# Splitting the attention output product in two halves and reordering the work between attention and FFN

**Profiler page.** One profiled execution on the slowest core, in us unless ns is written; L12 is line 12 of the kernel. 1 busy time (PEld: TensorE's weight loads), 2 busy tenths in 40 slices (PEclk: granted clock), 3 DMA queues, 4 the chain that ended last, 5 costly groups with the idle time before them and its releaser, 6 DMA issues.

```text
span 1427.7 us, 18697 instructions
## 1 busy us (share of the span) xinstructions
PE 1172.6 (82%) x6538; PEld 736.9 (52%) x6538; DVE 938.5 (66%) x1823; ACT 678.6 (48%) x1129; POOL 150.7 (11%) x169
## 2 busy tenths in 40 slices
PE   5369898989898988989898989898898889885532
PEld 4124765267635763476436763576347652664431
DVE  5685675757675776567575767577657754444877
ACT  1346245743575346723574357534672367334220
POOL 1600100010001000010001000100001000101445
PEclk9679998999989998999899999999899989997775
DMA  3930333041312142043304132214103320012411
GB/s 80 274 94 5 80 78 86 11 84 34 69 71 49 35 100 73 1 83 72 90 13 83 35 68 72 60 25 101 73 11 73 79 80 2 17 34 93 134 56 59
DMA packets 73580, 94.23 MB, mean 66 GB/s; under 512 B 8424, under 2 KB 64392, under 8 KB 73232
## 3 DMA queue, kind: packets, MB, share of 16 engines
q1 hardware_dynamic: 71728, 85.69, 24.6%
q0 software_dynamic: 1760, 7.34, 1.7%
HBM read 69.51 MB, written 23.10 MB: 65 GB/s over the span
## 4 chain that ended last, share of the span: by engine, by line
PE 55%; DVE 25%; ACT 11%; issue 6%; DMA 2%; POOL 1%; SPq 0%; POOLq 0%; DVEq 0%; ACTq 0%
PE psum L913 9%; PE psum L851 9%; PE psum L837 8%; PE psum L946 6%; PE psum L783 4%; PE psum L918 4%; DVE NM L1292 3%; PE psum L765 3%; PE psum L962 2%; PE psum L709 2%; DVE HV L1400 2%; ACT HV L1135 2%; ACT PR L1095 2%; ACT Q L1143 2%; PE psum L726 2%
## 5 line engine op out<-in xcount | busy, mean ns | idle before, releaser
L1095 ACT ACTIVATE PR<-psum 128x512 f32<-128x512 f32 x512 | 274.2, 597 | 101.6 <-PE psum L837 99.0
L1292 DVE TENSOR_REDUCE NM<-psum 128x1 f32<-128x512 f32 x256 | 169.3, 683 | 44.4 <-PE psum L765 44.4
L837 PE MATMUL psum<-QS,KS 99*128 99x512 bf16 x512 | 177.6, 407 | 17.3 <-ACT PR L1095 10.6
L1298 DVE TENSOR_REDUCE NM<-psum 128x2 f32<-128x1024 f32 x128 | 152.9, 1222 | 51.8 <-PE psum L783 51.3
L837 PEld LDWEIGHTS psum<-QS,KS 99*128 99x128 bf16 x512 | 48.4, 101 | 189.7 <-ACT PR L1095 137.5
L851 PE MATMUL psum<-PR,VA 128*32 128x512 f32 x1024 | 139.3, 617 | 0.7 <-ACT PR L1095 0.7
L765 PE MATMUL psum<-KS,QS 96*128 96x512 bf16 x256 | 99.6, 408 | 39.9 <-DMA KS<-qk_parts 16.7
L639 POOL TENSOR_SCALAR rms<-ss 128x2 f32<-128x2 f32 x48 | 12.8, 267 | 1130.6 <-DVE ss L1203 1130.0
L1117 ACT ACTIVATE SG<-psum 128x512 f32<-128x512 f32 x64 | 38.2, 597 | 168.1 <-PE psum L918 168.1
L962 PE MATMUL psum<-WUP_high,Hh 128*128 128x512 f32 x256 | 110.1, 430 | 0.1
L962 PE MATMUL psum<-WUP_low,Hh 128*128 128x512 f32 x256 | 103.4, 404 | 0.0
(11 more groups left out here) (199 smaller groups left out, 2541.6 us busy)
## 6 DMA issues: line engine op xcount, KB each, us to landing
HW<-in_hyper SPq DMA_DIRECT2D x32, 512.0 KB, 3.9
qk_parts<-QT SPq DMA_DIRECT2D x32, 384.0 KB, 4.7
QS<-qk_parts SPq DMA_DIRECT2D x96, 128.0 KB, 4.1
KS<-qk_parts SPq DMA_DIRECT2D x96, 128.0 KB, 4.1
XA<-in_x SPq DMA_DIRECT2D x8, 512.0 KB, 4.9
X<-in_x SPq DMA_DIRECT2D x8, 512.0 KB, 3.9
mid<-X SPq DMA_DIRECT2D x8, 512.0 KB, 2.6
x<-mid SPq DMA_DIRECT2D x8, 512.0 KB, 4.8
```

The costliest lines, as they stand in the source:

```text
L837: self.mm(psum[:, RING[at % 3], :], KS[0:STACK + 3, h, kc * P:(kc + 1) * P], QS[0:STACK + 3, h, :], True, True).then_inc(S["pe_score"], 1)
L1095: e.activation(PR[:, s % 2, j, :], psum[:, bank, :], ACT.Exp, scale=SOFTMAX_SCALE).then_inc(S["a_exp"], 1)
L1292: e.tensor_reduce(NM[:, h // G, t:t + 1, h % G], psum[:, bank:bank + 1, :], AX.X, ALU.max, negate=True).then_inc(S["d_lead"], 1)
L1298: e.tensor_reduce(NM[:, h // G, t:t + 2, h % G], psum[:, t:t + 2, :], AX.X, ALU.max, negate=True).then_inc(S["d_late"], 1)
```

**Starting point.**

| | before |
|---|---|
| median of three runs | 1434.11 us |
| profiled execution, its own time | 1429.62 us |
| its span | 1427.7 us |
| PE busy | 1172.6 us (82%) |
| VectorE (DVE) busy | 938.5 us (66%) |
| ScalarE (ACT) busy | 678.6 us (48%) |
| chain that ended last: PE, DVE, ACT, issue | 55%, 25%, 11%, 6% |

**Reference program.**

```python
q, k, v = split(h @ W_q.T), split(h @ W_k.T), split(h @ W_v.T)   # h = ada_rmsnorm(x), 16 heads of 16
attn = softmax(0.25 * einsum('bnqd,bnkd->bnqk', q, k))
o = einsum('bnqk,bnkd->bnqd', attn, v).transpose(0, 2, 1, 3).reshape(b, l, 256)
x = x + a_alpha * (o @ W_o.T)
x = x + f_alpha * (silu(g @ gate_w.T) * (g @ hidden_w.T) @ out_w.T + out_b)   # g = ada_rmsnorm(x)
```

**Patch.** The order of the heads' output work is changed. The first 128 columns of `ON` are turned and split ahead of attention step 15, and their half of the product by W_o (`out_first`, both token halves) stands behind the last step. The second columns are turned behind V's first half, and `out_second` adds their products in the same PSUM banks. The PSUM banks of `turn_on` are exchanged. The K half's product moves behind `out_second`, its parts behind the norm sums, its last part behind the second `norm_scaled`, which itself moves ahead of the first `norm_out`; V's second half moves ahead of `out_second`.

```diff
-    for s in range(LEAD + 6, STEPS):
-        attention_step(E, b, s)
+    attention_step(E, b, STEPS - 2)
+    E.turn_on(b, 0)
+    attention_step(E, b, STEPS - 1)
     if more:
         E.qk_product(n, 0, 0, 2)
     E.products(b, STEPS - 1)
     E.group_out(b, NG - 1)
     E.use_table(ACT.Silu)
-    if more:
-        E.qk_product(n, 0, 1, 3)
+    E.out_first(b)
     E.group_norm(b, NG - 1, 6)
-    for c in range(KC):
-        E.turn_on(b, c)
     if more:
         E.v_product(n, 0, 7)
         E.qk_parts(n, 0, 0)
+    E.turn_on(b, 1)
+    if more:
+        E.v_product(n, 1, 6)
         E.qk_low(n, 0, 0)
     for th in range(2):
-        E.out_product(b, th)
+        E.out_second(b, th)
     if more:
-        E.qk_parts(n, 0, 1)
+        E.qk_product(n, 0, 1, 3)
     E.out_residual(b, 0)
     E.norm_sums("f", b, 0)
     if more:
-        E.qk_low(n, 0, 1)
+        for th in range(2):
+            E.v_out(n, th, 7 - th)
     E.out_residual(b, 1)
     E.norm_scaled("f", b, 0)
     E.norm_sums("f", b, 1)
     if more:
-        E.v_product(n, 1, 6)
-        for th in range(2):
-            E.v_out(n, th, 7 - th)
+        E.qk_parts(n, 0, 1)
+    E.norm_scaled("f", b, 1)
+    if more:
+        E.qk_low(n, 0, 1)
     E.hyper(b, 0)
     E.norm_turned("f", b, 0)
     E.norm_out("f", b, 0)
-    E.norm_scaled("f", b, 1)
     E.norm_turned("f", b, 1)
...
             def turn_on(self, b, c):
-                self.e.wait_ge(S["d_on"], 4 * b + 4)
-                if c == 1 and b + 1 == B:
-                    self.e.wait_ge(S["d_late"], 16 * B)
+                self.e.wait_ge(S["d_on"], 4 * b + 2 * c + 2)
...
-            def out_product(self, b, th):
+            def out_part(self, th, kc):
+
+                for t2 in range(2):
+                    t = 2 * th + t2
+                    for k, (h, w) in enumerate(((OTh, WOh), (OTh, WOl), (OTl, WOh))):
+                        ins = self.mm(psum[:, 4 + th, t2 * D:(t2 + 1) * D], h[:, kc, t * P:(t + 1) * P], w[:, kc, :],
+                                      kc == 0 and k == 0 and t2 == 0, kc == KC - 1 and k == 2, skip_group_check=True)
+                return ins
+
+            def out_first(self, b):
+                self.e.wait_ge(S["d_otl"], 2 * b + 1)
+                for th in range(2):
+                    self.out_part(th, 0)
+
+            def out_second(self, b, th):
                 self.e.wait_ge(S["d_otl"], 2 * b + 2)
...
+                self.out_part(th, 1).then_inc(S["pe_wo"], 1)
...
+                if half == 0:
+                    reach(e, S["pe_av"], STEPS * n)
                 self.e.activation(QT[:, wq, 0, :], psum[:, bank, :], ACT.Copy).then_inc(S["a_q_hi"], 1)
```

More of the change, by code:

```diff
@@ L89 @@
     qk_product = qk_parts = qk_low = v_product = v_out = no_part
-    turn_on = out_product = out_residual = hyper = use_table = no_part
+    turn_on = out_first = out_second = out_residual = hyper = use_table = no_part
     ffn_half = ffn_high = ffn_low = ffn_act = ffn_parts = ffn_out = ffn_residual = ffn_bias = no_part
@@ L870, in turn_on @@
             def turn_on(self, b, c):
-                self.e.wait_ge(S["d_on"], 4 * b + 4)
-                if c == 1 and b + 1 == B:
-                    self.e.wait_ge(S["d_late"], 16 * B)
+                self.e.wait_ge(S["d_on"], 4 * b + 2 * c + 2)
                 for t in range(TT):
-                    ins = self.turn(psum[:, c, t * P:(t + 1) * P], ON[:, t, c * P:(c + 1) * P], ident[:, :])
+                    ins = self.turn(psum[:, 1 - c, t * P:(t + 1) * P], ON[:, t, c * P:(c + 1) * P], ident[:, :])
                 ins.then_inc(S["pe_ont"], 1)
-            def out_product(self, b, th):
-                self.e.wait_ge(S["d_otl"], 2 * b + 2)
[L880 to L886, removed]
+            def out_part(self, th, kc):
[10 more added lines that the diff above has]
+            def out_second(self, b, th):
+                self.e.wait_ge(S["d_otl"], 2 * b + 2)
+                self.out_part(th, 1).then_inc(S["pe_wo"], 1)
             def hyper(self, b, q):
@@ L1103, in turn_on @@
                 self.e.wait_ge(S["pe_ont"], 2 * b + c + 1)
-                self.e.activation(OTh[:, c, :], psum[:, c, :], ACT.Copy).then_inc(S["a_oth"], 1)
+                self.e.activation(OTh[:, c, :], psum[:, 1 - c, :], ACT.Copy).then_inc(S["a_oth"], 1)
             def hyper(self, b, q):
@@ L1360, in turn_on @@
                 e.wait_ge(S["a_oth"], 2 * b + c + 1)
-                e.tensor_tensor(OTl[:, c, :], psum[:, c, :], f32(OTh[:, c, :]), ALU.subtract).then_inc(S["d_otl"], 1)
+                e.tensor_tensor(OTl[:, c, :], psum[:, 1 - c, :], f32(OTh[:, c, :]), ALU.subtract).then_inc(S["d_otl"], 1)
             def out_residual(self, b, th):
```

**Outcome.** New time over old: 1.0085, so slower.

The changed kernel takes 1446.8 us (median of four runs, 1443.8 to 1452.97) against 1435.2 us (1429.18 to 1436.98): the ratio is 1.0085, 95% interval 1.0057 to 1.0112. It is slower by 0.85%, where 1427 us was forecast.

The account below looks back on a forecast made before the run. At the attention-to-FFN handover no engine was taken as full: PE, ScalarE and VectorE alternate in one chain. FFN about 1.1 us earlier, 0.2 us charged, net 0.9 us a batch, about 7 us in all: 1427 us, range 1417 to 1436.

Parts of the forecast that it names:

- Attention's last steps: In attention's last steps, ScalarE's exponentials limit; 0.6 us of ScalarE and four transposes added, mostly hidden, charged 0.2 us.
- The chain to the FFN: After the last division: residual 298.17 to near 296.3 us, scaling 302.25 to about 300 us, FFN about 1.1 us earlier.
- The order of waits: Behind the last division: six matmuls before the first residual instead of twelve, no key half's remainder ahead on VectorE.
- Net 0.9 us a batch, about 7 us in all: Whole kernel, eight batches: what is left of the shorter handover to the FFN, 0.9 us a batch, about 7 us.
- The slower way that was named: K's parts leave later, KS loads at 308.12 us slip 2 us or more, first maxima product waits; 1442 us; slower 0.13.

**Why the prediction was wrong.**

**The main cause.** The kernel became slower because TensorE ran longer at 1.2 GHz: mean granted clock 0.889 for 0.915, about 77 us more at the half level, with TensorE busy 27 us longer for the same number of products. The four stages in which the clock was lower grew by 24.4 us, more than the 11.0 us that the change gained at the handover. With TensorE's idle gaps filled by unused products in both kernels (clock 0.951 and 0.954) the changed one took 1394.97 us and the one before 1398.12 us: with most falls of the clock gone, the 11.6 us by which the change was behind are gone too. That it is then ahead, by 3.15 us, is not clear of noise.

**Attention's last steps: nearly right.** An added 0.2 us a batch was forecast for the copy and transposes put among the exponentials, with ScalarE as the limit there. From the 49th exponential to the 64th, the last, it was 9.54 us against 9.53: nothing was added. ScalarE was not the limit by itself, since it waited for TensorE in these steps (0.33 us in most of them), and its idle time hid the copy.

**The chain to the FFN: right, and worth more.** The order of waits was as forecast. The first residual (attention's output added to x) was forecast 1.9 us earlier and the scaling 2.25 us; counted from the last exponential, they came 1.79 and 2.39 us earlier. The FFN's first product was forecast 1.1 us earlier and came 1.51 us earlier.

**The step that failed** is "Net 0.9 us a batch, about 7 us in all": the earlier start of the FFN was carried to the end of every batch as if the rest stayed as long as it was. The rest is TensorE's, and its length depends on the clock. The stages from the FFN's first product to its first output product, between FFN and up products, and of the up and down products grew by 6.8, 2.1 and 8.8 us over eight batches, and attention up to its 49th exponential by 6.7 us, each at a lower mean clock than before (0.885 for 0.945 in the up and down products). The trace of the kernel before already showed the half clock around the FFN's start, in the second batch 0.87 and 0.88 on average:

```profile
302.25:306.43 4.18, 1.76 (x9) 1.53 (x10) 3.50 (x12) 1.13 (x2) 1.96 (x3) 0.87 1.12 155
306.43:316.50 10.07, 10.07 (x58) 8.90 (x57) 4.78 (x7) 3.59 (x6) 1.67 (x1) 0.88 0.81 166
```

Equal matmuls took 0.41 us there and 0.28 us a little later; the prediction took no term from them.

That the clock falls on account of idle gaps follows from the filling, in both kernels. That it depends on when they come follows from three things: the 1.73 us gap between FFN and up stage has the same length in both kernels, and products behind it take 0.40 us in one and 0.63 us in the other, while in an earlier batch of the changed kernel this stretch ran at full clock; 0.93 us more of dense work in every batch made the changed kernel 7.9 us faster (1438.88 us); and its batches, which take 157.0 us each from the third on (153.4 to 155.8 us before the change), settle at 157.0 us again when the first one is given 1.87 us more of work. The Trainium skill, in "TensorE: Matmul & The Clock Gate", section "What's actually happening", states that activity is watched in a window that runs freely and does not reset when a kernel starts. The traces agree that the same gap can be followed by either clock level. Why the batches settle at 157.0 us rather than at a better distance was not isolated, nor which of the filled gaps matters most.

**A smaller step that was missed.** GpSimd's addition of the bias is released by the second scaling, which the change moves ahead of the first norm output. So it now runs during the first of the FFN's two remainders on VectorE, and stretches it: 1.68 us in the changed kernel, where it took 0.68 to 0.69 us. Before, the addition met the second remainder instead, at its end, and that took 0.92 to 1.10 us. With gaps filled, TensorE idles 0.85 us at the FFN's start of the changed kernel and 0.24 us in the kernel before, and with GpSimd held until both remainders are made, the changed kernel took 1387.61 us instead of 1394.97. This is why only 0.42 us a batch is left of the 1.16 us by which the handover is shorter at full clock. In the changed kernel as it stands the wait is hidden under products at the half clock: TensorE was busy all 8.32 us of that stretch. There the same kind of collision cost time in the last two layers, where a remainder took 2.87 us instead of 0.69: this is most of the 2.3 us that were lost outside the stages with the lower clock.

The stretched remainder starts 1.61 us into GpSimd's 2.74 us and ends 0.55 us behind its end. Other stretched remainders, in both kernels, started 1.0 to 2.4 us into the addition and ended 0.55 to 0.56 us behind it too. The Trainium skill, in "SBUF — State Buffer", section "Who interferes with whom", says that a VectorE instruction with two SBUF inputs contends with a GpSimd instruction that reads SBUF, and that the later one blocks. The trace agrees: 0.55 us of the remainder came behind GpSimd's end, wherever it had started, and the whole takes 0.69 us without GpSimd.

**The slower way that was named did not happen.** K's loads were to slip by 2 us and hold the first maxima product. They were issued 19.19 us behind the last exponential, and 20.45 us behind it before the change: earlier, not later; and TensorE's only wait for KS was one of 16.5 us in the whole kernel, as before (16.7).

**What to carry to other kernels.**

Where the granted clock falls to half again and again, a stage's time before the change is no constant that may be carried over. Give the clock a term of its own, from rows at either level, and a range that allows for it in every stage behind an idle gap. To judge a reordering, compare both orders once with TensorE's gaps filled by unused products; this separates the order from the clock, and here the filling alone was worth 35.6 us to the kernel before (1398.12 us against 1433.71 beside it). And when an instruction moves, see what it releases on the other engines: here a scaling moved by one place let GpSimd loose on VectorE's next subtraction.

**What the runs showed of the hardware.**

- More work made the kernel faster: 0.93 us of dense products in each batch took it from 1446.8 to 1438.88 us, with the mean clock up from 0.889 to 0.901.
- A repeated program can settle into a rhythm with the clock: batches of 157.00 to 157.05 us five times in a row, and of 156.94 to 157.02 us four times after 1.87 us of added work in the first batch. With eight products more in every batch, one program had runs around 1436 us and around 1448 us on the same chip.
- A VectorE subtraction with both inputs in SBUF took 0.69 us alone, and 0.92 to 2.87 us when it started during a GpSimd addition, ending about 0.55 us behind that addition each time. Once, where the two began within the same hundredth of a microsecond and VectorE was not held up, GpSimd's addition took 2.91 us instead of 2.34.
